# Expert products of a mixture of experts: both parts of the second weights behind one stationary load, weight splits ahead of the first rows, counts one product sooner

## The diff under test

Three things. (1) The second product of a block loads the hidden values' high part once and multiplies it with both parts of the second weights side by side (512 columns, into both halves of the PSUM bank); the hidden values' low part multiplies the high weights alone (256 columns, into the first half). VectorE adds the two halves of the bank and the bias in two dependent passes instead of one. (2) All four chunks that come first (the first weights of tiles 0 and 1) are split before the first rows are taken, instead of two; tile 0's loop splits the second weights alone. (3) The products that sum the counts stand behind the third token product instead of the fourth.

```diff
--- before.py
+++ after.py
@@ -2350,7 +2350,7 @@
                 last = pe.matmul(bank, front.xt[:, k, P * t:P * t + P], front.w[:, k, 0:D], start=(k == 0),
                                  stop=(k == KD - 1))
             last.then_inc(self.s["hidden"].sem, 1)
-            if t == 3:
+            if t == 2:
                 pe.wait_ge(self.s["counted"].sem, self.s["counted"].at(1))
                 pe.matmul(ps[:, self.PLACE, 0:E8], front.before[:, :], self.count[:, :], start=True, stop=True)
                 pe.matmul(ps[:, self.PLACE, E8:2 * E8], front.ones[:, :], self.count[:, :], start=True, stop=True
@@ -2593,6 +2593,7 @@
         b_in = [c.sig(f"me_b_in{i}") for i in range(BUF)]
         row_in = [c.own_sig(f"me_row_in{i}") for i in range(2)]
         stored = [c.own_sig(f"me_stored{i}") for i in range(2)]
+        half_added = c.sig("me_half_added")
         turned, h_high, h_low, w_high, w_low, mm, s_full, high, low, out, added, biased = (c.sig(k) for k in (
             "me_turned", "me_h_high", "me_h_low", "me_w_high", "me_w_low", "me_mm", "me_full", "me_high", "me_low",
             "me_out", "me_added", "me_biased"))
@@ -2617,7 +2618,7 @@
 
         def chunks_at(u, b):
 
-            soon = [chunk_at(0, u + 1, q) for q in range(2)] if u + 1 < TILES else []
+            soon = [chunk_at(0, u + 1, q) for q in range(2)] if 1 <= u < TILES - 1 else []
             table = dict(zip((0, 1), soon))
             table.update({2 + q: chunk_at(1, u, q) for q in range(2)})
             return [table[k] for k in SPLITS.get(b, ()) if k in table]
@@ -2744,11 +2745,12 @@
                         n = SUB * u + a
                         if n >= 2:
                             pe.wait_ge(added.sem, added.at(n - 1))
-                        terms = [(b, i, j) for b in range(HB) for i, j in TERMS]
-                        for m, (b, i, j) in enumerate(terms):
-                            last = pe.matmul(ps[:, OUT + n % 2, 0:D], mid[:, u % 2, b, i, P * a:P * a + P],
-                                             w[:, u % 2, 1, j, D * b:D * b + D], start=(m == 0),
-                                             stop=(m == len(terms) - 1))
+                        for b in range(HB):
+                            pe.matmul(ps[:, OUT + n % 2, :].rearrange("p (j n) -> p j n", j=2),
+                                      mid[:, u % 2, b, 0, P * a:P * a + P], w[:, u % 2, 1, :, D * b:D * b + D],
+                                      start=(b == 0), stop=False)
+                            last = pe.matmul(ps[:, OUT + n % 2, 0:D], mid[:, u % 2, b, 1, P * a:P * a + P],
+                                             w[:, u % 2, 1, 0, D * b:D * b + D], start=False, stop=(b == HB - 1))
                         last.then_inc(out.sem, 1)
 
                 pr.tensor(pe)
@@ -2784,8 +2786,8 @@
                                        bias=in_bias[:, k:k + 1]).then_inc(h_high.sem, 1)
 
                 pr.scalar(act)
-                split(0)
-                split(1)
+                for n in range(4):
+                    split(n)
                 take(0)
                 for u in range(TILES):
                     act.wait_ge(b_in[u % BUF].sem, b_in[u % BUF].at(32 * (u // BUF + 1)))
@@ -2832,11 +2834,14 @@
                         n = SUB * u + a
                         dve.wait_ge(out.sem, out.at(n + 1))
                         dve.tensor_tensor(result[:, u % 2, a, :], ps[:, OUT + n % 2, 0:D], b2[:, u % BUF, :],
+                                          ALU.add).then_inc(half_added.sem, 1)
+                        dve.wait_ge(half_added.sem, half_added.at(n + 1))
+                        dve.tensor_tensor(result[:, u % 2, a, :], ps[:, OUT + n % 2, D:2 * D], result[:, u % 2, a, :],
                                           ALU.add).then_inc(added.sem, 1)
 
                 pr.vector(dve)
-                split(0)
-                split(1)
+                for n in range(4):
+                    split(n)
                 take(0)
                 for u in range(TILES):
                     for b in range(HB):
@@ -2861,7 +2866,7 @@
             b_in[i].passed(32 * len(range(i, TILES, BUF)))
         for s, k in ((turned, TILES), (h_high, KD * TILES), (h_low, KD * TILES), (w_high, 4 * TILES), (w_low, 4 * TILES),
                      (mm, HB * TILES), (s_full, HB * TILES), (high, HB * TILES), (low, HB * TILES),
-                     (out, SUB * TILES), (added, SUB * TILES), (biased, NT)):
+                     (out, SUB * TILES), (half_added, SUB * TILES), (added, SUB * TILES), (biased, NT)):
             s.passed(k)
```

## What the kernel has to compute

```python
h = x @ W_in + b_in
t = h.reshape(B * S, -1)
probs = jax.nn.softmax(t @ W_gate + b_gate, axis=-1)
topv, topi = jax.lax.top_k(probs, 2)
topv = topv / jnp.sum(topv, axis=-1, keepdims=True)
route = jnp.zeros_like(probs).at[jnp.arange(t.shape[0])[:, None], topi].set(topv)
mid = jax.nn.relu(jnp.einsum('nd,edh->neh', t, W1) + b1)      # W1: 8 x 256 x 1024
eout = jnp.einsum('neh,ehd->ned', mid, W2) + b2               # W2: 8 x 1024 x 256
moe_out = jnp.einsum('ne,ned->nd', route, eout)
out = moe_out.reshape(B, S, -1) @ W_out + b_out
```

## Baseline

| | |
|---|---|
| median of 3 runs | 1424.01 us (1423.39 to 1424.27) |
| profiled execution | 1422.38 us, span 1420.6 us |
| TensorE busy / VectorE / ScalarE | 1295.1 (91%) / 1021.4 (72%) / 886.0 us (62%) |
| first product, L2735, 1104 matmuls of 256 columns | 141.4 us |
| second product, L2749, 1104 matmuls of 256 columns | 136.6 us |
| low parts of the weights on VectorE, L2816, x92 | 110.4 us, 1222 ns each |
| high parts of the weights on ScalarE, L2776, x92 | 99.9 us, 1145 ns each |
| result plus bias on VectorE, L2834, x46 | 17.4 us, 417 ns each |

### One profiled run, no edit

The page is one execution under the profiler, slowest core; times in us unless marked ns, Lnnn a source line. Parts: engine busy times, 40 slices in busy tenths (PEclk is TensorE's granted clock), DMA queues, the critical chain, the costliest instruction groups (busy, mean ns, idle before and its releaser), DMA issues. The chain is left out here.

```text
span 1420.6 us, 27666 instructions
## 1 busy us (share of the span) xinstructions
PE 1295.1 (91%) x9692; PEld 1034.9 (73%) x9692; DVE 1021.4 (72%) x2026; ACT 886.0 (62%) x2214; POOL 453.3 (32%) x625
## 2 busy tenths in 40 slices
PE   7899999989699999999999766689987799999996
PEld 3534444436699999987888544578876799999995
DVE  7787887816566666667667996588866588888773
ACT  5436676675566666653210665578763788888873
POOL 4212221229434333343000656211101144444430
PEclk9979999999899999999999876699997799999998
DMA  3926334000000000030000400132204577777855
GB/s 92 263 50 161 47 55 73 11 2 5 31 2 1 2 2 1 2 111 16 1 1 1 99 1 1 25 75 46 47 1 146 178 227 231 230 235 233 234 147 185
DMA packets 96944, 116.15 MB, mean 82 GB/s; under 512 B 22577, under 2 KB 82215, under 8 KB 96807
## 3 DMA queue, kind: packets, MB, share of 16 engines
q1 hardware_dynamic: 89891, 99.96, 26.1%
q0 software_dynamic: 4416, 12.06, 2.7%
q10 hardware_dynamic: 2500, 2.36, 0.5%
HBM read 88.47 MB, written 16.55 MB: 74 GB/s over the span
## 5 line engine op out<-in xcount | busy, mean ns | idle before, releaser
L888 ACT ACTIVATE sa_probs<-ps 128x512 f32<-128x512 f32 (+1 forms) x304 | 154.5, 578 | 87.3 <-PE ps L841 86.2
L912 DVE TENSOR_REDUCE sa_top<-ps 128x2 f32<-128x1024 f32 (+3 forms) x160 | 171.9, 1115 | 40.4 <-PE ps L817 26.0
L2735 PE MATMUL ps<-me_h,me_w_parts 128*128 128x256 f32 x1104 | 141.4, 289 | 4.9 <-issue 3.1
L2735 PEld LDWEIGHTS ps<-me_h,me_w_parts 128*128 128x128 f32 x1104 | 138.0, 194 | 6.4 <-issue 3.2
L2749 PE MATMUL ps<-me_w_parts,me_mid 128*128 128x256 f32 x1104 | 136.6, 284 | 0.0
L2749 PEld LDWEIGHTS ps<-me_w_parts,me_mid 128*128 128x128 f32 x1104 | 132.6, 189 | 0.0
L3348 ACT ACTIVATE room<-ps,cx_top 128x154 f32<-128x154 f32 x256 | 96.5, 391 | 35.0 <-DVE cx_top L3404 34.4
L2816 DVE TENSOR_TENSOR me_w_parts<-me_chunk,me_w_parts 128x1024 fp32r<-128x1024 f32 x92 | 110.4, 1222 | 10.1 <-ACT me_w_parts L2776 8.6
L2800 ACT ACTIVATE me_full<-ps,me_b 128x256 f32<-128x256 f32 x184 | 94.7, 514 | 36.0 <-PE ps L2735 35.8
L2846 DVE TENSOR_TENSOR me_mid<-me_full,me_mid 128x256 fp32r<-128x256 f32 x184 | 89.7, 505 | 36.0 <-ACT me_mid L2802 35.8
L3222 POOL TENSOR_TENSOR room<-room 128x512 f32<-128x512 f32 x64 | 67.0, 1047 | 141.0 <-DVE room L3412 140.9
(11 more groups left out here) (472 smaller groups left out, 3276.6 us busy)
## 6 DMA issues: line engine op xcount, KB each, us to landing
me_chunk<-in_L_ffn_W_dram SPq DMA_DIRECT2D x92, 512.0 KB, 4.0
sa_k<-scr_k SPq DMA_DIRECT2D x48, 128.0 KB, 4.6
sa_q<-scr_q SPq DMA_DIRECT2D x96, 64.0 KB, 4.5
cn_qd<-cn_qh SPq DMA_DIRECT2D x60, 64.0 KB, 2.1
scr_q<-room SPq DMA_DIRECT2D x6, 512.0 KB, 4.1
scr_k<-room SPq DMA_DIRECT2D x6, 512.0 KB, 5.7
me_b<-in_L_ffn_b_dram SPq DMA_DIRECT2D x23, 128.0 KB, 4.1
room<-in_L_ffn_w_dram SPq DMA_DIRECT2D x2, 1024.0 KB, 6.2
```

The source lines that it names most:

```text
L888: act.activation(probs[:, step % self.PROBS, h0:h0 + many, 0:w], src[:, :, 0:w], ACT.Exp, scale=DH ** -0.5).then_inc(exped.sem, 1)
L912: dve.tensor_reduce(top2[:, k % 2, k0 // 512, h0:h0 + many, sb % HBLK], src[:, :, 0:w], AX.X, ALU.max).then_inc(freed.sem, 1)
L2735: last = pe.matmul(ps[:, MID + n % 4, 0:RT], w[:, u % 2, 0, i, DM * k + P * b:DM * k + P * b + P], h[:, u % 2, j, k, :], start=(m == 0), s ...
```

## On the chip

About level: a run takes 0.36% less time than it did.

| | before | after |
|---|---|---|
| median | 1424.13 us (14 runs) | 1418.94 us (14 runs, 1415.65 to 1422.84) |
| ratio | | 0.9964, 95% interval 0.9956 to 0.9973 |
| profiled execution | 1422.38 us, span 1420.6 us | 1418.62 us, span 1416.7 us |

What follows compares the result with a forecast made beforehand. The prediction took TensorE to set the pace on the expert tiles and summed -4.9 (second product) - 3 (start) - 0.6 (counts) + 0.45 (second pass) = -8 us, giving 1416.0 us, range 1412.0 to 1420.8.

Steps and rivals of the forecast that it cites:

- TensorE sets the pace in the steady tiles: Expert tiles, steady stretch: TensorE busy for all 100 us of 100, VectorE with 86.04 us of work and ScalarE 86.79.
- The second product: Expert tiles: two matmuls per block instead of three, same 768 columns, save 13 ns in each of 368 blocks, -4.9 us.
- a fixed cost per instruction: Second product: what goes is a per-instruction cost, from 235 ns per 512-column matmul and 124 ns per 256-column one.
- The start: First tiles: with splits done before the rows arrive, TensorE's stop and part of the slow stretch go; -3 us, -2 to -4.
- ScalarE then sets the pace: Start of the tiles: once the stop goes, ScalarE, freed of two splits of about 1.1 us each, sets the pace.
- The counts: Before the tiles: their product, no longer behind a fourth token product, lets the chain to the row numbers come 0.6 us sooner.
- VectorE's second pass over the last result: After the last product: adding the two halves in two passes lengthens the end by one 0.42 us pass, say +0.45 us.
- The strongest way to slower: Two added VectorE passes make TensorE wait 0.6 us in each of 23 tiles: 14 us lost, 1430 us; unlikely, slower 0.05.

## Review

### Why the prediction was right in direction and range, and where its sum was wrong

The forecast was 1416.0 us, 8 us less, in a range of 1412.0 to 1420.8; the kernel took 1418.94 us, 5.1 us less (ratio 0.9964, 0.9956 to 0.9973). The main cause of the gain is the start of the tiles, where a stop of TensorE and the slow clock after it went, not the cheaper second product: with the splits of the second tile's first weights alone moved ahead of the first rows the kernel was 3.7 us faster (ratio 0.9974, 0.9963 to 0.9985), with the new second product alone 1.7 us (0.9988, 0.9978 to 0.9997). These two intervals overlap, but the traces put them in the same order: 3.25 us less at the start, against 2.1 us less over the tiles and 0.46 us more at the end. That the time fell within the range does not vouch for the sum: more than half of its largest term did not come.

**TensorE sets the pace in the steady tiles: right.** It is busy for 100 of 100 us before and after, and after 1128 us it waits for no engine until the last tiles.

**The second product, forecast at -4.9 us: this is the step that failed, by its size.** The price per matmul was taken from whole stretches divided by their number, 8.46 us / 36 = 235 ns for 512 columns (a stretch of another stage) and 5.96 us / 48 = 124 ns for 256, which gave 13 ns saved per block of 128 hidden units. What came was less: from start to start the second product of a tile went from 5.79 to 5.70 us and the step from tile to tile from 11.94 to 11.85 us. These are 5.6 ns per block and 2.1 us over the tiles.

Two things made the 13 ns too large. Each stretch includes, once, the end of its last matmul (it takes 0.28 us although the next starts 0.12 us after it), and that end was multiplied with the count. From start to start the same two stretches give 230 and 121 ns, and so 11 ns per block. The larger part is that the wide matmul is slower in its new place, 236 ns on the average. The first of each tile takes 0.32 us until the next start, and this is shared by 16 wide matmuls here and by 36 there; the others take 230 ns between narrow ones and 228 among themselves. With 236 in place of 230 the saving is 5 to 6 ns, as measured. The timeline after shows single steps at the full clock:

```profile
1242.13 0.28 PE L2752 MATMUL ps<-me_w_parts,me_mid 128*128 128x256 f32 x1
1242.25 0.39 PE L2749 MATMUL ps<-me_w_parts,me_mid 128*128 128x512 f32 x1
1242.48 0.28 PE L2752 MATMUL ps<-me_w_parts,me_mid 128*128 128x256 f32 x1
```

The wide matmul takes 0.23 us until the next start and the narrow one 0.12, together 0.35 us. Before, three steps of 0.12 us made 0.36.

The notion behind the term, a fixed cost per instruction that goes with it, was loose as well. A 256-column matmul takes 120 ns to the next start, and 256 more columns make a step 110 ns longer (230 against 120), so putting 256 columns behind another product's load can save only some 10 ns. That columns alone do not set the narrow step was measured: with its 256 columns cut to 128 a block lost only 8 of the some 55 ns that these columns take. That it waits for its fresh stationary operand instead is the likely reason, and it is argued, not shown. A fixed price of the instruction it is not: 48 bf16 products of 128 columns, each with a load of its own in the trace, followed each other every 56 ns, the fp32 transposes of 128 columns, each with its load too, every 108 to 110 ns. The page "TensorE: Matmul & The Clock Gate" of the Trainium skill, section "LDWEIGHTS (loading the stationary operand)", gives columns / 1.2 ns, by which 128 columns take 107 ns (an estimate from it); the step of the fp32 transposes is near it, the step of the bf16 products is half of it, and the 0.19 us that the profile records for one load of the second product is longer than the whole step of 0.12 us. The section "Back-to-back issue gap" of the same page of the Trainium skill gives N / 2.4 + 2.5 for an isolated matmul, 216 ns for 512 columns; here the wide step was 230 ns, and 236 with the first of each tile, and the measurement decides. How the 5.6 ns divide between the load and the instruction was not separated.

**The start, forecast at -3 us, between -2 and -4, by a stop of TensorE that goes and a slow clock that goes with it: right, and by the mechanism named.** Before, TensorE stood still for 3.05 us until VectorE had split the second chunk of tile 1's first weights, and then had a granted clock of 0.50 (1.2 GHz) for 4.2 us. With the splits ahead, the stretch from the second half of tile 0's first product to tile 0's second product fell from 14.98 to 11.73 us, and to 11.71 with the splits alone. The clock is a loss of its own: with 48 products that nobody reads filling the stop, nothing else changed, the clock stayed at 1.00 (2.4 GHz) and the same stretch took 13.24 us. That is one profiled execution, but this stretch repeated within 0.02 us in the traces of kernels that have the same start. About half of the 3.25 us is therefore clock; the other 1.5 us come, at the same clock, with the two splits out of the way. ScalarE then sets the pace, as forecast: it is busy for 4.20 of 4.20 us after 1117.3 us, and TensorE pauses 0.78 and 0.70 us for it. The page "TensorE: Matmul & The Clock Gate" of the Trainium skill says in its section "What's actually happening" that the throttled clock is the resting state and activity releases it; these runs agree (0.50 after the idle stop, 1.00 after the filled one).

**The counts, forecast at -0.6 us because their product no longer stands behind the fourth token product: 0.70 us in this pair of traces, but not shown to be the change's doing.** The stretch from the first token product to the first transposed rows fell from 29.09 to 28.39 us. With the splits alone, where the counts were not touched, it was shorter still, 28.25 us, and the product of the counts started 0.05 us after them: there the token products had run faster (a granted clock of 0.72 against 0.60 before) and the fourth was out of the way. What the move is worth depends on the clock that the token products meet, and lies between 0 and 0.9 us, an estimate (1080.22 - 1079.26 = 0.96 us of waiting before, 0.05 after). It was not timed alone.

**VectorE's second pass over the last result, forecast at +0.45 us: right**, +0.46 us.

**The strongest way to slower, VectorE holding up TensorE by its two added passes: it did not come.** VectorE has 90.63 us of work in 100 (forecast 93), and TensorE never waits for it in the steady tiles. But the margin shrank. The low parts of the next tile's rows were ready 1.5 us ahead of need before (1249.94 against 1251.45 us) and 1.0 us after (1246.13 against 1247.15).

With the pace at -2.1 instead of -4.9, the forecast's own sum gives -2.1 - 3.0 - 0.7 + 0.46 = -5.3 us, and 5.1 were measured (3.8 to 6.3); with the counts at nothing it gives -4.6 us, so the times do not settle that term. The profiled span moved by 3.9 us only, since +0.47 us came ahead of the stage and +0.99 us from the read-back and output products, whose code is unchanged. That last part took between 27.7 and 30.3 us in the six traces with no order by kernel.

### What to carry to other kernels

Price a matmul in a dense stream from start to start, and in the mix in which it will run. Whole stretches divided by their count gave 13 ns saved per block, the same stretches from start to start 11, and the mix itself 5.6. Merging two 256-column products behind one stationary operand saves only the few ns by which each exceeds its columns, as the columns have to run all the same. Where a product is so narrow that its columns no longer set its step, as the 128-column ones above, it should save more; no run here tried that. A stop of TensorE costs itself and the slow clock after it, so look first for the one stop at a stage's start: moving two splits of about 1.1 us each into idle time ahead of it gave 3.7 us, a third fewer matmuls in 23 second products 1.7 us.

### What the runs showed that was not expected

- Cutting a 256-column product to 128 columns took 8 ns off a block where its columns take some 55, and the recorded steps of the narrow and the wide matmul moved from 120 and 230 to about 60 and 285 ns. The sum of the two can be read, the single step not; why it moved stays open.
- 48 bf16 products of 128 columns of an identity, 2.86 us of work that nobody reads, kept the granted clock at 1.00 through a stop after which it had been 0.50, and so sped up the kernel's own stretch by 1.74 us.
- An unchanged part of the kernel moved by up to 6.9 us between profiled executions (token products starting between 1074.4 and 1081.3 us), more than the whole effect studied. Inside the stage the stretch from the second half of tile 0's first product to tile 0's second product repeated: 14.98 and 14.96 us with two chunks split ahead of the first rows, 11.73, 11.71 and 11.73 us with four.
